# New slots for the last two halves and other passes over the integer weights in an attention block with a quantised FFN

## The chip, the cores and the metric

One core of a Trainium2 chip runs the whole program. The metric is the time of one execution in microseconds. Before the change it is 366.61, the median of three runs (365.11 to 366.79).

## The reference

A pre-layer-norm transformer block on x of shape (4, 512, 256) in bf16:

```python
x = x + attention(layernorm(x), W_qkv, b_qkv, W_out, b_out)     # 16 heads of 16, causal softmax
h = layernorm(x)
gate = silu(h @ ((wq_gate - 128) * s_gate).T)                    # 704 hidden columns, int32 weights
up = h @ ((wq_up - 128) * s_up).T
x = x + (gate * up) @ ((wq_down - 128) * s_down).T
```

The integer weights are float32 after the subtraction of 128; the output is float32.

## The kernel before, in words

There are 4 batches, 2 halves each, so 8 halves c = 0 to 7. Half 0 of a batch holds the query tiles 0 and 3 (128 rows each), half 1 the tiles 1 and 2. A unit m is one query tile for 4 heads: 8 units for each half, N = 64 in all. The causal mask makes a unit 128 to 512 keys wide.

Each engine runs its own list of instructions, written out by a loop over slots n (`for n in range(LAST)`, one on each engine), and they meet at semaphores. In slot n TensorE writes the scores of unit n (`scores`), ScalarE copies them from PSUM (`scores_to_sbuf`, L353) and takes the exponential of unit n-3 (`exponentials`, L361), VectorE finds the maximum of unit n-2, subtracts it (L587) and sums and divides unit n-5 (L596, L609); a DMA transposes the result, and in slot n+8 TensorE multiplies it by V (`head_products`, L800), which is called product m below. In the first slots ScalarE also normalises batch 1 and prepares the weights.

Once the 8 units of a half are done, its own chain follows, at the slots that `HALF_SLOT` gives, counted from slot 8c: `heads_out` (ScalarE copies the head outputs, L343), OT (TensorE transposes them, ScalarE copies), W (output projection, L751; ScalarE copies it, L333), `res` (two slots on VectorE: bias, residual sum, statistics L455, then the deviations by way of GpSimd), FT (transposition of the normalised rows, L757; ScalarE copies them to x1T, L335), `gate` (six slots, one for each hidden tile t: 12 matmuls of L815 into a PSUM bank, tanh on ScalarE L398, then `gated` L617 and `hid` L623 on VectorE), `down` (six slots, L828, four matmuls as the profile counts them) and `y` (L646, then the store). I write GU(c,t) for the 12 matmuls of gate and up. `gate_up` waits for the `hid` of the tile two before, since there are two banks. On ScalarE and VectorE the tanh comes one slot after GU, gated and hid two. Product 0 of a half waits until `heads_out` of the half before has freed its bank.

The lists are in order: within a slot TensorE does scores, OT/W/FT, GU, down, product.

The weights: the matmuls of L815 take each of the two matrices as a sum of three bf16 parts. `whole_weights` (ScalarE) writes the integers less 128 in float32 (L406, slot 0), casts that to part 0 (L413, slot 1); `rests` (VectorE, L631) subtracts the part from the whole; L413 in slot 4 casts part 1, VectorE subtracts again, and L413 in slot 7 casts part 2. For the down matrix ScalarE subtracts 128 (L415, L417, slot 6) and VectorE multiplies by the scale (L635, L637, slot 9).

Of the kernel before, what the change touches and what calls it, by code (L numbers as in the profile page):

```python
# [5 lines left out]
def preln_attention_ffn(nc, x, w_qkv, b_qk, b_v, w_out, b_out, wq_gate, wq_up, wq_down, s_gate, s_gate_rest,  # L6
# [15 lines left out]
    P = 128  # L22
# [28 lines left out]


    LAG_MAX, LAG_EXP, LAG_SUM, LAG_PV = 2, 3, 5, 8
    LAST = N + LAG_PV + 18

    def unit(m):

# [11 lines left out]
    for m in range(N):  # L69
# [7 lines left out]
    HALF_SLOT = {"heads_out": LAG_PV + 8, "OT": LAG_PV + 9, "W": LAG_PV + 10, "res": LAG_PV + 11, "FT": LAG_PV + 13,  # L77
                 "gate": LAG_PV + 14, "down": LAG_PV + 17, "y": LAG_PV + 24}
    LAG_GATE = 2
    KEYS_SLOT = {0: QKV_SLOT["K0"] + 2, 1: QKV_SLOT["K1"] + 3}  # L80
    MIX = [(-1, name, 0) for name in QKV]
    MIX += sorted([(U * b + QKV_SLOT[name], name, b + 1) for b in range(B - 1) for name in QKV] +
                  [(UH * c + HALF_SLOT[name], name, c) for c in range(C) for name in ("OT", "W", "FT")])
    USE = {(name, at): k for k, (_, name, at) in enumerate(MIX)}

    def mix_at(n):
# [2 lines left out]
    def half_at(n, name, steps=1):  # L89

        for c in range(C):
            k = n - UH * c - HALF_SLOT[name]
            if 0 <= k < steps:
                return c, k
        return None

    with ExitStack() as ctx:
# [6 lines left out]
        def sem(name):  # L104
            return ctx.enter_context(nc.semaphore(name))
# [214 lines left out]
        def _(act):  # L320
# [77 lines left out]
                nc.scalar.activation(tanh_g[0:HP[t], k % 2, :], gate_up_bank(c, t)[0:HP[t], 0, :], ACT.Tanh,  # L398
                                     scale=half_gate[0:HP[t], t:t + 1]).then_inc(tanh_done, 1)

            def whole_weights(n):
                for j, (src, whole, dst) in enumerate(((wg_i, wg_f, wg), (wu_i, wu_f, wu))):
                    if n == 0:
                        if j == 0:
                            act.wait_ge(in_ffn, 16 * 4)
                        nc.scalar.activation(whole, src[:, :, :], ACT.Copy, bias=-ZERO_POINT).then_inc(w_whole, 1)  # L406
                    for part, slot in enumerate((1, 4, 7)):
                        if n == slot:
                            if part == 0:
                                act.wait_ge(w_whole, j + 1)  # L410
                            else:
                                act.wait_ge(w_rest, 2 * (part - 1) + j + 1)
                            nc.scalar.copy(dst[:, part, :, :], whole).then_inc(w_whole, 1)  # L413
                if n == 6:
                    nc.scalar.activation(wd[:, 0:HT - 1, :], wd_i[:, 0:HT - 1, :], ACT.Copy,  # L415
                                         bias=-ZERO_POINT).then_inc(wd_whole, 1)
                    nc.scalar.activation(wd[0:HP[-1], HT - 1, :], wd_i[0:HP[-1], HT - 1, :], ACT.Copy,  # L417
                                         bias=-ZERO_POINT).then_inc(wd_whole, 1)
# [10 lines left out]
            for n in range(LAST):  # L429
                b, r = divmod(n, U)  # L430
                if n < N:
                    scores_to_sbuf(n)
                if half_at(n, "heads_out"):
                    heads_out(half_at(n, "heads_out")[0])
                if b < B - 1 and r == NORM1_SLOT + 2:
                    first_norm(b + 1, norm_scale)
                if half_at(n, "FT") and half_at(n, "FT")[0] < C - 1:
                    second_norm(half_at(n, "FT")[0], norm_scale)
                for name, at in mix_at(n):
                    mix_out(name, at)  # L440
                if half_at(n - 1, "gate", HT):
                    gate_tanh(*half_at(n - 1, "gate", HT))
                if 0 <= n - LAG_EXP < N:
                    exponentials(n - LAG_EXP)
                if b < B - 1 and r == NORM1_SLOT + 1:
                    first_norm(b + 1, norm_centre)
                if half_at(n + 1, "FT") and half_at(n + 1, "FT")[0] < C - 1:
                    second_norm(half_at(n + 1, "FT")[0], norm_centre)
                whole_weights(n)

        @block.vector
        def _(dve):
# [173 lines left out]

            def rests(part):

                for j, (rest, w) in enumerate(((wg_f, wg), (wu_f, wu))):
                    dve.wait_ge(w_whole, 2 * (part + 1) + j + 1)  # L630
                    nc.vector.tensor_tensor(rest, rest, w[:, part, :, :], ALU.subtract).then_inc(w_rest, 1)  # L631

            def scale_down():
                dve.wait_ge(wd_whole, 2)
                nc.vector.tensor_tensor(wd[:, 0:HT - 1, :], wd[:, 0:HT - 1, :],  # L635
                                        sdown[:, :].unsqueeze(1).to_broadcast([P, HT - 1, D]), ALU.mult).then_inc(wd_ready, 1)
                nc.vector.tensor_tensor(wd[0:HP[-1], HT - 1, :], wd[0:HP[-1], HT - 1, :], sdown[0:HP[-1], :],  # L637
                                        ALU.mult).then_inc(wd_ready, 1)

            def finish(c):  # L640
                b, i = divmod(c, 2)
# [21 lines left out]
                                    ALU.mult).then_inc(scales, 1)  # L663
            dve.wait_ge(scales, 16 * 5 + 4)
            dve.wait_ge(in_x, 16)
            for n in range(LAST):
                b, r = divmod(n, U)
                new, old = n - LAG_MAX, n - LAG_SUM
                has_new, has_old = 0 <= new < N, 0 <= old < N
                norm1 = r - NORM1_SLOT if b < B - 1 and NORM1_SLOT <= r < NORM1_SLOT + 2 else None  # L670
                res = half_at(n, "res", 2)
                gu = half_at(n - LAG_GATE, "gate", HT)
                if has_new:
                    maximum(new, 1)
# [24 lines left out]
                for name, at in mix_at(n - 1):  # L699
                    if name in QKV[1:] and n > 0:  # L700
                        bias_projection(name, at)
                if res:
                    second_norm(res[0], 0 if res[1] == 0 else 4)
                if has_old:
                    divide_by_sum(old, (0, 1))
                if has_new:
                    maximum(new, 4)
                if half_at(n, "y"):
                    finish(half_at(n, "y")[0])
                if norm1 == 1:  # L710
# [186 lines left out]
```

## Time and profile before

| | |
|---|---|
| median of 3 runs | 366.61 us (365.11 to 366.79) |
| the profiled execution | 365.08 us, of which its span 363.3 |
| VectorE busy | 320.7 us (88%) |
| ScalarE busy | 265.8 us (73%) |
| TensorE busy | 241.2 us (66%), granted clock 0.845 of 2.4 GHz on the mean |
| chain that ended last, by engine | VectorE 54%, ScalarE 22%, TensorE 16%, rest 8% |
| same chain, largest lines | L596 12%, L609 9%, L587 8%, L353 7%, L815 6%, L828 5% |

The busy shares are means over stages. The chain tells which engine sets the pace at which place, so it is to be read in order of time: ScalarE from 18 to about 57 us, VectorE with short pieces of ScalarE and TensorE at each change of batch until 325, TensorE from there to 360, then the last addition and the store.

### The profile page before, as it was taken

The numbers are of one execution on the slowest core, as the hardware profiler recorded it, in microseconds if no ns is written. First come the engines' busy times: TensorE is split into PE (matmuls) and PEld (weight loads), VectorE is DVE, ScalarE is ACT, GpSimd is POOL, SyncE is SP. The second block draws the span as 40 slices with busy tenths as digits, with TensorE's granted clock in tenths as the row PEclk, the third lists the DMA queues.
The fourth block names the chain that finished last, engine by engine and source line by source line (L and its number), as shares of the span: only waits on it lengthen the run. The fifth ranks groups of instructions, "written<-read, shape, count | busy, mean of one in ns | idle before, by whom it ended". The sixth has DMA issues, their size and how long they took to land.

```text
span 363.3 us, 6562 instructions
## 1 busy us (share of the span) xinstructions
PE 241.2 (66%) x2050; PEld 169.8 (47%) x2064; DVE 320.7 (88%) x1523; ACT 265.8 (73%) x475; POOL 15.2 (4%) x22
## 2 busy tenths in 40 slices
PE   0645454646249675948768785678587855679996
PEld 0312122424116564736546674456355644557874
DVE  5656999999998999998997999999989999993642
ACT  1499999985998987749989887857979678253220
POOL 6010000000100000001000000000000000000000
PEclk9975656675666998789969896999799989899999
DMA  6700044463444443424234443443545335443000
GB/s 185 266 20 1 18 81 80 81 117 71 91 74 83 80 80 63 91 48 104 55 62 79 110 80 70 94 102 61 73 73 103 72 60 101 94 82 76 0 31 29
DMA packets 93155, 28.55 MB, mean 79 GB/s; under 512 B 85888, under 2 KB 92608, under 8 KB 93120
## 3 DMA queue, kind: packets, MB, share of 16 engines
q1 hardware_dynamic: 92096, 27.87, 37.3%
q10 hardware_dynamic: 1024, 0.27, 0.4%
q8 instruction: 16, 0.26, 0.3%
q14 instruction: 19, 0.16, 0.1%
HBM read 4.00 MB, written 2.10 MB: 17 GB/s over the span
## 4 chain that ended last, share of the span: by engine, by line
DVE 54%; ACT 22%; PE 16%; issue 4%; DMA 1%; POOL 0%; SPq 0%; ACTq 0%; DVEq 0%
DVE folded_sum L596 12%; DVE probs L609 9%; DVE probs L587 8%; ACT probs L353 7%; PE ps_f L815 6%; PE ps_y L828 5%; DVE fold_b L573 3%; DVE hid L623 3%; DVE top L581 3%; ACT xn L374 3%; DVE gated L617 3%; ACT probs L361 3%; ACT centred L366 2%; DVE fold_c L576 2%; DVE stats L455 2%
## 5 line engine op out<-in xcount | busy, mean ns | idle before, releaser
L783 PE MATMUL ps_s<-k_alone,q_dense 128*128 128x128 bf16 (+3 forms) x254 | 69.9, 353 | 64.4 <-ACT probs L353 63.0
L353 ACT CAST probs<-ps_s 128x512 bf16<-128x512 f32 (+1 forms) x176 | 85.4, 559 | 33.9 <-PE ps_s L786 27.2
L361 ACT ACTIVATE probs<-probs 128x512 bf16<-128x512 bf16 (+1 forms) x64 | 82.0, 1281 | 6.2 <-DVE probs L587 5.7
L596 DVE SCALAR_TENSOR_TENSOR folded_sum<-probs 128x64 bf16<-128x64 bf16 (+3 forms) x256 | 67.3, 316 | 2.4 <-ACT probs L361 2.4
L783 PEld LDWEIGHTS ps_s<-k_alone,q_dense 128*128 128x128 bf16 x256 | 26.7, 110 | 91.2 <-ACT probs L353 80.0
L609 DVE TENSOR_SCALAR probs<-probs,rtotal 128x128 bf16<-128x128 bf16 (+3 forms) x256 | 64.2, 292 | 0.0
L815 PE MATMUL ps_f<-x1T,wg 128*128 128x256 bf16 (+1 forms) x288 | 42.9, 289 | 28.3 <-DVE hid L623 28.2
L828 PE MATMUL ps_y<-wd_i,hid 128*128 128x256 f32 (+1 forms) x192 | 56.6, 424 | 0.0
L587 DVE TENSOR_SCALAR probs<-probs,top 128x512 bf16<-128x512 bf16 (+2 forms) x192 | 47.9, 310 | 0.0
L815 PEld LDWEIGHTS ps_f<-x1T,wg 128*128 128x128 bf16 (+1 forms) x288 | 27.5, 105 | 40.5 <-DVE hid L623 34.4
L786 PE MATMUL ps_s<-mask,ident 128*128 128x128 bf16 x192 | 45.4, 246 | 0.3 <-issue 0.2
L815 PE MATMUL ps_f<-x1T,wu 128*128 128x256 bf16 (+1 forms) x288 | 42.0, 285 | 0.0
L828 PEld LDWEIGHTS ps_y<-wd_i,hid 128*128 128x128 f32 (+1 forms) x192 | 36.1, 207 | 7.3 <-issue 3.4
L398 ACT ACTIVATE tanh_g<-ps_f,half_gate 128x256 f32<-128x256 f32 (+1 forms) x48 | 24.0, 500 | 16.6 <-PE ps_f L815 16.6
L617 DVE SCALAR_TENSOR_TENSOR gated<-tanh_g,ps_f 128x256 f32<-128x256 f32 (+1 forms) x48 | 19.8, 412 | 16.9 <-ACT tanh_g L398 16.9
L800 PEld LDWEIGHTS ps_o<-v_all,probsT 128*128 128x128 bf16 x640 | 26.8, 102 | 12.4 <-issue 4.8
L815 PEld LDWEIGHTS ps_f<-x1T,wu 128*128 128x128 bf16 (+1 forms) x288 | 30.0, 104 | 4.0
L800 PE MATMUL ps_o<-v_all,probsT 128*128 128x16 bf16 x640 | 26.8, 173 | 2.1 <-ACT o_all L343 2.1
L298 POOL TENSOR_TENSOR dev<-veps,half 128x2 bf16<-128x2 bf16 (+1 forms) x12 | 9.9, 829 | 326.6 <-DVE minus_mean L471 326.6
L623 DVE SCALAR_TENSOR_TENSOR hid<-gated,both,ps_f 128x256 f32<-128x256 f32 (+1 forms) x48 | 22.6, 472 | 0.4
L786 PEld LDWEIGHTS ps_s<-mask,ident 128*128 128x128 bf16 x192 | 20.6, 107 | 0.8 <-issue 0.8
L390 ACT ACTIVATE probs<-probs,minus_top 128x128 bf16<-128x128 bf16 x64 | 20.9, 427 | 0.0
(89 smaller groups left out, 316.7 us busy)
## 6 DMA issues: line engine op xcount, KB each, us to landing
out<-y_out SPq DMA_DIRECT2D x8, 256.0 KB, 2.8
k_alone<-k_dense SPq DMA_DIRECT2D x64, 16.0 KB, 1.8
probsT<-probs SPq DMA_TRANSPOSE x64, 3.7
x_sb<-in_x SPq DMA_DIRECT2D x1, 768.0 KB, 8.9
wg_i<-in_wq_gate SPq DMA_DIRECT2D x1, 704.0 KB, 8.7
wu_i<-in_wq_up SPq DMA_DIRECT2D x1, 704.0 KB, 8.3
wd_i<-in_wq_down SPq DMA_DIRECT2D x1, 640.0 KB, 8.3
wqkv<-in_w_qkv SPq DMA_DIRECT2D x1, 384.0 KB, 6.4
```

The source lines that it names most:

```text
L353: nc.scalar.copy(unit_cols(m)[:, w * i:w * (i + 1)], ps_s[:, k % RING, 0:w]).then_inc(scores_out, 1)
L361: nc.scalar.activation(unit_cols(m), unit_cols(m), ACT.Exp, scale=SCALE).then_inc(exp_done, 1)
L587: done = nc.vector.tensor_scalar(v, v, top[:, m % U, h:h + 1], None, ALU.subtract)
L596: done = nc.vector.scalar_tensor_tensor(folded_sum[:, h, 0:w], v[:, 0:w], 1.0, v[:, w:2 * w], ALU.mult, ALU.add, accum_out=total[:, m % U, ...
L609: done = nc.vector.tensor_scalar(v, v, rtotal[:, m % U, h:h + 1], None, ALU.mult)
L617: nc.vector.scalar_tensor_tensor(gated[0:HP[t], k % 2, :], tanh_g[0:HP[t], k % 2, :], 1.0, gate_up_bank(c, t)[0:HP[t], 0, :], ALU.add, ALU ...
L623: nc.vector.scalar_tensor_tensor(hid[0:HP[t], c % 2, t, :], gated[0:HP[t], k % 2, :], both[0:HP[t], t:t + 1], gate_up_bank(c, t)[0:HP[t], ...
L783: done = nc.tensor.matmul(bank[:, w * j:w * (j + 1)], q_dense[:, b % 2, h // 8, P * qt:P * qt + P], k_alone[:, b % 2, h, 0:w], start=(qt > ...
L786: done = nc.tensor.matmul(bank[:, w * (j + 1) - P:w * (j + 1)], ident[:, :], mask[:, 0, :], start=False, stop=True)
L800: done = nc.tensor.matmul(ps_o[:, TILES[i].index(qt), f:f + HD], probsT[:, m % XQ, (qt + 1) * h + kb, :], v_all[:, QT * b + kb, f:f + HD], ...
L815: done = nc.tensor.matmul(gate_up_bank(c, t)[0:h, j, :], w[:, p // KT, p % KT, P * t:P * t + h], x1T[:, c % 2, p % KT, :], start=(p == 0), ...
L828: done = nc.tensor.matmul(ps_y[:, q, :], hid[0:h, c % 2, t, P * q:P * q + P], wd[0:h, t, :], start=(t == 0 and q == 0), stop=(t == HT - 1) ...
```

## The change

It has two parts.

**The slots of the last two halves.** Halves 6 and 7 get a table of their own. LAG_PV is 8 and N is 64.

| step | half 6 before | half 6 now | half 7 before | half 7 now |
|---|---|---|---|---|
| heads_out | 64 | 64 | 72 | 72 |
| OT | 65 | 64 | 73 | 73 |
| W | 66 | 65 | 74 | 74 |
| res | 67 | 66 | 75 | 75 |
| FT | 69 | 68 | 77 | 77 |
| gate | 70 | 68 | 78 | 77 |
| down | 73 | 71 | 81 | 80 |
| y | 80 | 78 | 88 | 86 |

**The weights.** ScalarE writes part 0 straight from the integers in bf16 (slot 0) and casts part 1 as before (slot 4); its passes of L413 in slots 1 and 7, L415 and L417 are gone. VectorE forms the first rest from the integers in one instruction (subtract 128, subtract part 0), writes the second rest straight as part 2 in bf16, and does the down matrix in one instruction (subtract 128, multiply). It now waits for the four weight loads ahead of its loop.

```diff
-    LAST = N + LAG_PV + 18
+    LAST = N + 23
...
+    LAST_SLOT = {C - 2: {"heads_out": N, "OT": N, "W": N + 1, "res": N + 2, "FT": N + 4, "gate": N + 4, "down": N + 7,
+                         "y": N + 14},
+                 C - 1: {"heads_out": N + 8, "OT": N + 9, "W": N + 10, "res": N + 11, "FT": N + 13, "gate": N + 13,
+                         "down": N + 16, "y": N + 22}}
...
+    def slot_of(c, name):
+        return LAST_SLOT[c][name] if c in LAST_SLOT else UH * c + HALF_SLOT[name]
...
-            def whole_weights(n):
-                for j, (src, whole, dst) in enumerate(((wg_i, wg_f, wg), (wu_i, wu_f, wu))):
+            def weight_parts(n):
+
+                for j, (src, rest, dst) in enumerate(((wg_i, wg_f, wg), (wu_i, wu_f, wu))):
                     if n == 0:
                         if j == 0:
                             act.wait_ge(in_ffn, 16 * 4)
-                        nc.scalar.activation(whole, src[:, :, :], ACT.Copy, bias=-ZERO_POINT).then_inc(w_whole, 1)
-                    for part, slot in enumerate((1, 4, 7)):
...
+                        nc.scalar.activation(dst[:, 0, :, :], src[:, :, :], ACT.Copy, bias=-ZERO_POINT).then_inc(w_parts, 1)
+                    if n == 4:
+                        act.wait_ge(w_rest, j + 1)
+                        nc.scalar.copy(dst[:, 1, :, :], rest).then_inc(w_parts, 1)
...
-                    dve.wait_ge(w_whole, 2 * (part + 1) + j + 1)
-                    nc.vector.tensor_tensor(rest, rest, w[:, part, :, :], ALU.subtract).then_inc(w_rest, 1)
+                for j, (src, rest, w) in enumerate(((wg_i, wg_f, wg), (wu_i, wu_f, wu))):
+                    dve.wait_ge(w_parts, 2 * part + j + 1)
+                    if part == 0:
+                        nc.vector.scalar_tensor_tensor(rest, src[:, :, :], -ZERO_POINT, w[:, 0, :, :], ALU.add,
+                                                       ALU.subtract).then_inc(w_rest, 1)
+                    else:
+                        nc.vector.tensor_tensor(w[:, 2, :, :], rest, w[:, 1, :, :], ALU.subtract).then_inc(w_rest, 1)
...
+                nc.vector.scalar_tensor_tensor(wd[:, 0:HT - 1, :], wd_i[:, 0:HT - 1, :], -ZERO_POINT,
+                                               sdown[:, :].unsqueeze(1).to_broadcast([P, HT - 1, D]), ALU.add,
+                                               ALU.mult).then_inc(wd_ready, 1)
...
             dve.wait_ge(in_x, 16)
+            dve.wait_ge(in_ffn, 16 * 4)
```

**First place: ScalarE, slots 0 to 2.** Before:

```order
L353 CAST probs<-ps_s 128x512
L406 ACTIVATE wg_i<-wg_i 128x1408
L406 ACTIVATE wu_i<-wu_i 128x1408
L353 CAST probs<-ps_s 128x512 x4
L366 ACTIVATE centred<-x_sb,minus_mean 128x256 x4
L413 CAST wg<-wg_i 128x1408
L413 CAST wu<-wu_i 128x1408
L353 CAST probs<-ps_s 128x512
```

Now:

```order
L363 CAST probs<-ps_s 128x512
L417 ACTIVATE wg<-wg_i 128x1408
L417 ACTIVATE wu<-wu_i 128x1408
L363 CAST probs<-ps_s 128x512 x4
L376 ACTIVATE centred<-x_sb,minus_mean 128x256 x4
L363 CAST probs<-ps_s 128x512
```

The two casts ahead of the copy of unit 2 are gone (L353 is L363 now, L413 was the casts).

**Second place: TensorE from product 61 to the output transposition of half 7 before, and from GU(6,1) to product 63 now.** `ps_f` is GU, `ps_y` down, `ps_o` a product (x8 for units of even number, x12 for odd), `ps_x<-ident` OT or FT. Before:

```order
L800 MATMUL ps_o<-v_all,probsT 128x16 x12
L815 MATMUL ps_f<-x1T,wg 128x256 x6
L815 MATMUL ps_f<-x1T,wu 128x256 x6
L828 MATMUL ps_y<-wd_i,hid 128x256 x2
L800 MATMUL ps_o<-v_all,probsT 128x16 x8
L815 MATMUL ps_f<-x1T,wg 128x256 x6
L815 MATMUL ps_f<-x1T,wu 128x256 x6
L800 MATMUL ps_o<-v_all,probsT 128x16 x12
L815 MATMUL ps_f<-x1T,wg 128x256 x6
L815 MATMUL ps_f<-x1T,wu 128x256 x6
L757 MATMUL ps_x<-ident,o_all 128x128 x4
```

Now:

```order
L823 MATMUL ps_f<-x1T,wg 128x256 x6
L823 MATMUL ps_f<-x1T,wu 128x256 x6
L836 MATMUL ps_y<-wd_i,hid 128x256 x2
L807 MATMUL ps_o<-v_all,probsT 128x16 x12
L823 MATMUL ps_f<-x1T,wg 128x256 x6
L823 MATMUL ps_f<-x1T,wu 128x256 x6
L836 MATMUL ps_y<-wd_i,hid 128x256 x2
L807 MATMUL ps_o<-v_all,probsT 128x16 x8
L823 MATMUL ps_f<-x1T,wg 128x256 x6
L823 MATMUL ps_f<-x1T,wu 128x256 x6
L836 MATMUL ps_y<-wd_i,hid 128x256 x2
L807 MATMUL ps_o<-v_all,probsT 128x16 x12
```

Product 63 (x12; the fourth row from the end before, the last row now) stood behind GU(6,0) and GU(6,1); it now stands behind GU(6,0) to GU(6,3) and the first down step of half 6.

**Third place: TensorE around the second transposition (FT) of half 7.** Before:

```order
L828 MATMUL ps_y<-wd_i,hid 128x256 x2
L751 MATMUL ps_x<-wout,oT 128x256 x4
L815 MATMUL ps_f<-x1T,wg 128x256 x6
L815 MATMUL ps_f<-x1T,wu 128x256 x6
L828 MATMUL ps_y<-wd_i,hid 128x256 x2
L815 MATMUL ps_f<-x1T,wg 64x256 x6
L815 MATMUL ps_f<-x1T,wu 64x256 x6
L828 MATMUL ps_y<-wd_i,hid 128x256 x4
L757 MATMUL ps_x<-ident,xn 128x128 x4
L828 MATMUL ps_y<-wd_i,hid 128x256 x2
```

Now:

```order
L823 MATMUL ps_f<-x1T,wg 64x256 x6
L823 MATMUL ps_f<-x1T,wu 64x256 x6
L836 MATMUL ps_y<-wd_i,hid 128x256 x2
L758 MATMUL ps_x<-wout,oT 128x256 x4
L836 MATMUL ps_y<-wd_i,hid 128x256 x6
L764 MATMUL ps_x<-ident,xn 128x128 x4
L823 MATMUL ps_f<-x1T,wg 128x256 x6
L823 MATMUL ps_f<-x1T,wu 128x256 x6
```

Between the projection W and FT there stood two GU and three down steps, and one down step behind FT; now three down steps stand between them, and GU(7,0) follows FT directly.

## Rows read from the trace of the kernel before

**Rows 1.** Busy time by stretch: us, busy us (count) of PE, PEld, DVE, ACT, POOL; clock, DMA, GB/s.

```profile
18.00:58.00 40.00, 18.78 (x85) 8.12 (x84) 31.68 (x121) 39.08 (x63) 1.01 (x1) 0.64 0.22 41
58.00:98.00 40.00, 19.95 (x192) 12.38 (x194) 39.79 (x211) 33.73 (x57) 1.11 (x1) 0.63 0.40 78
...
330.00:360.00 30.00, 29.16 (x218) 23.12 (x216) 14.68 (x42) 7.72 (x16) 0.73 (x1) 1.00 0.06 21
```

**Rows 2.** Timeline of ScalarE, head: start, duration (us), engine, line, operation, tiles, count.

```profile
24.94 1.38 ACT L413 CAST wg<-wg_i 128x1408 bf16<-128x1408 f32 x1
...
27.46 0.61 ACT L353 CAST probs<-ps_s 128x512 bf16<-128x512 f32 x1
...
47.36 1.27 ACT L415 ACTIVATE wd_i<-wd_i 128x1280 f32<-128x1280 int32 x1
...
48.83 2.01 ACT L353 CAST probs<-ps_s 128x512 bf16<-128x512 f32 x4
```

**Rows 3.** Timeline of VectorE, head, with the idle time ahead of a row.

```profile
26.35 1.63 DVE L631 TENSOR_TENSOR wg_i<-wg_i,wg 128x1408 f32<-128x1408 f32 x1 [1.69 <-ACT wg L413]
...
51.67 0.35 DVE L550 TENSOR_SCALAR k_dense<-k_dense,bias_qk 128x512 bf16<-128x512 bf16 x1 [0.38 <-ACT k_dense L338]
...
57.48 0.35 DVE L550 TENSOR_SCALAR q_dense<-q_dense,bias_qk 128x512 bf16<-128x512 bf16 x1 [0.57 <-ACT q_dense L338]
```

**Rows 4.** Groups by line and form, VectorE: busy us, mean ns of one, idle us before.

```profile
L596 DVE SCALAR_TENSOR_TENSOR folded_sum<-probs 128x256 bf16<-128x256 bf16 x64 | 23.2, 416 | 0.0
...
L596 DVE SCALAR_TENSOR_TENSOR folded_sum<-probs 128x64 bf16<-128x64 bf16 x64 | 10.4, 216 | 2.4 <-ACT probs L361 2.4
```

**Rows 5.** Timeline of VectorE, end: the statistics of half 6.

```profile
321.86 0.72 DVE L455 BATCH_NORM_STATS2 stats<-x_sb 128x6 f32<-128x256 bf16 x2
```

**Rows 6.** Timeline of TensorE, end.

```profile
324.30 0.45 PE L800 MATMUL ps_o<-v_all,probsT 128*128 128x16 bf16 x12
...
327.27 0.38 PE L757 MATMUL ps_x<-ident,xn 128*128 128x128 bf16 x4 [1.37 <-ACT xn L374]
...
331.39 0.81 PE L815 MATMUL ps_f<-x1T,wg 128*128 128x256 bf16 x6
...
332.70 0.45 PE L800 MATMUL ps_o<-v_all,probsT 128*128 128x16 bf16 x12
333.00 0.82 PE L815 MATMUL ps_f<-x1T,wg 128*128 128x256 bf16 x6
...
336.49 1.03 PE L828 MATMUL ps_y<-wd_i,hid 128*128 128x256 f32 x4
337.36 0.60 PE L751 MATMUL ps_x<-wout,oT 128*128 128x256 bf16 x4
...
343.50 0.38 PE L757 MATMUL ps_x<-ident,xn 128*128 128x128 bf16 x4
...
344.64 0.82 PE L815 MATMUL ps_f<-x1T,wg 128*128 128x256 bf16 x6
...
346.04 1.13 PE L828 MATMUL ps_y<-wd_i,hid 64*128 64x256 f32 x4
347.10 0.83 PE L815 MATMUL ps_f<-x1T,wg 128*128 128x256 bf16 x6
...
350.12 0.83 PE L815 MATMUL ps_f<-x1T,wg 128*128 128x256 bf16 x6 [0.23 <-DVE hid L623]
...
354.58 0.84 PE L815 MATMUL ps_f<-x1T,wg 128*64 128x256 bf16 x6
...
356.00 3.92 PE L828 MATMUL ps_y<-wd_i,hid 128*128 128x256 f32 x16
```

**Rows 7.** Timeline of ScalarE, end: the projection of half 7 copied.

```profile
338.00 0.58 ACT L333 CAST p_sb<-ps_x 128x512 bf16<-128x512 f32 x1 [2.30 <-PE ps_x L751]
```

**Rows 8.** Timeline of TensorE around 258 us.

```profile
257.95 0.39 PE L783 MATMUL ps_s<-k_alone,q_dense 128*128 128x512 bf16 x1 [2.51 <-ACT probs L353]
```

**Rows 9.** Busy time by stretch behind that place.

```profile
258.40:265.10 6.70, 4.81 (x33) 3.63 (x33) 6.67 (x35) 5.28 (x12) 0.00 (x0) 0.50 0.40 78
```

More of the change, by code:

```diff
@@ L79, in preln_attention_ffn @@
     LAG_GATE = 2
+    LAST_SLOT = {C - 2: {"heads_out": N, "OT": N, "W": N + 1, "res": N + 2, "FT": N + 4, "gate": N + 4, "down": N + 7,
+                         "y": N + 14},
+                 C - 1: {"heads_out": N + 8, "OT": N + 9, "W": N + 10, "res": N + 11, "FT": N + 13, "gate": N + 13,
+                         "down": N + 16, "y": N + 22}}
+    CHAIN = ("OT", "W", "FT")
+    def slot_of(c, name):
+        return LAST_SLOT[c][name] if c in LAST_SLOT else UH * c + HALF_SLOT[name]
     KEYS_SLOT = {0: QKV_SLOT["K0"] + 2, 1: QKV_SLOT["K1"] + 3}
@@ L82, in preln_attention_ffn @@
     MIX += sorted([(U * b + QKV_SLOT[name], name, b + 1) for b in range(B - 1) for name in QKV] +
-                  [(UH * c + HALF_SLOT[name], name, c) for c in range(C) for name in ("OT", "W", "FT")])
+                  [(slot_of(c, name), name, c) for c in range(C) for name in CHAIN],
+                  key=lambda use: (use[0], use[1] in CHAIN and CHAIN.index(use[1])))
     USE = {(name, at): k for k, (_, name, at) in enumerate(MIX)}
@@ L91, in half_at @@
         for c in range(C):
-            k = n - UH * c - HALF_SLOT[name]
+            k = n - slot_of(c, name)
             if 0 <= k < steps:
@@ L203, in preln_attention_ffn @@
         scales = sem("scales")
-        w_whole = sem("w_whole")
+        w_parts = sem("w_parts")
         w_rest = sem("w_rest")
-        wd_whole = sem("wd_whole")
         wd_ready = sem("wd_ready")
@@ L405, in whole_weights @@
                             act.wait_ge(in_ffn, 16 * 4)
-                        nc.scalar.activation(whole, src[:, :, :], ACT.Copy, bias=-ZERO_POINT).then_inc(w_whole, 1)
-                    for part, slot in enumerate((1, 4, 7)):
[L408 to L418, printed above, removed]
+                        nc.scalar.activation(dst[:, 0, :, :], src[:, :, :], ACT.Copy, bias=-ZERO_POINT).then_inc(w_parts, 1)
+                    if n == 4:
+                        act.wait_ge(w_rest, j + 1)
+                        nc.scalar.copy(dst[:, 1, :, :], rest).then_inc(w_parts, 1)
             act.dma_start(bias_qk[:, :], b_qk).then_inc(in_bias, 16)
@@ L448, in _ @@
                     second_norm(half_at(n + 1, "FT")[0], norm_centre)
-                whole_weights(n)
+                weight_parts(n)
         @block.vector
@@ L627, in rests @@
             def rests(part):
-                for j, (rest, w) in enumerate(((wg_f, wg), (wu_f, wu))):
-                    dve.wait_ge(w_whole, 2 * (part + 1) + j + 1)
-                    nc.vector.tensor_tensor(rest, rest, w[:, part, :, :], ALU.subtract).then_inc(w_rest, 1)
-            def scale_down():
[L634 to L638, printed above, removed]
+                for j, (src, rest, w) in enumerate(((wg_i, wg_f, wg), (wu_i, wu_f, wu))):
[5 more added lines that the diff above has]
+                        nc.vector.tensor_tensor(w[:, 2, :, :], rest, w[:, 1, :, :], ALU.subtract).then_inc(w_rest, 1)
+            def scale_down():
+                nc.vector.scalar_tensor_tensor(wd[:, 0:HT - 1, :], wd_i[:, 0:HT - 1, :], -ZERO_POINT,
+                                               sdown[:, :].unsqueeze(1).to_broadcast([P, HT - 1, D]), ALU.add,
+                                               ALU.mult).then_inc(wd_ready, 1)
+                nc.vector.scalar_tensor_tensor(wd[0:HP[-1], HT - 1, :], wd_i[0:HP[-1], HT - 1, :], -ZERO_POINT,
+                                               sdown[0:HP[-1], :], ALU.add, ALU.mult).then_inc(wd_ready, 1)
             def finish(c):
@@ L807, in gate_up @@
                 if k == 0:
-                    pe.wait_ge(w_whole, 8)
+                    pe.wait_ge(w_parts, 4)
+                    pe.wait_ge(w_rest, 4)
                 if t == 0:
```

## Prediction

> **What bounds the kernel now.** I read the busy time by stretch first, then the chain of waits in order of time, then the timelines of the stretches that the change touches.
>
> From 18 to 58 us ScalarE is busy 39.08 of 40.00 us and VectorE 31.68 [rows 1]: the head is ScalarE's. From 58 to 98 us VectorE is busy 39.79 of 40 [rows 1], and but for short pieces at each change of batch it stays so until 325 us. From 330 to 360 us TensorE is busy 29.16 of 30 [rows 1]: the tail is TensorE's, and there an instruction put earlier on its list puts another one later. So the two parts of the change are priced apart: the weights by what ScalarE's list loses before 58 us, the slots by a replay of TensorE's list from 325 us on. The sum is made against the profiled execution, 365.08 us (span 363.3); the median of the three runs is 1.53 higher.
>
> **The head, removed from ScalarE.** The two casts of slot 1 take from 24.94 to 27.46, 2.52 us [rows 2], and ScalarE waits for nothing there. VectorE's first subtraction had been idle 1.69 us for the first of them [rows 3]; now its input is ready by 21.5, when the slot 0 pass ends, so it doesn't hold ScalarE's second cast up. Everything on both engines up to the down matrix comes 2.52 us sooner. The down pass goes from 47.36 to 48.83, 1.47 us [rows 2], so ScalarE is 3.99 ahead. Here the pace passes to VectorE: it had waited 0.38 us for the key copy at 51.67 and 0.57 for the query copy at 57.48 [rows 3], and its lead can grow by those alone: 2.52 + 0.38 + 0.6 = 3.5 us (the 0.6 with the small gap that goes with it). The last two casts, another 2.5 us of ScalarE, come after it has left the path: they are worth nothing.
>
> **The head, added to VectorE.** No instruction more, but three change their form. The first rest was a tensor-tensor of 1408 float32 columns at 1.63 us [rows 3]. Now it is a scalar-tensor-tensor with an int32 operand, which no row shows at this size. Nearest rows: that operation takes 416 ns for 256 bf16 columns and 216 for 64 [rows 4], 1.04 ns a column, so 1408 give 1.6 us. I take no difference. Upper bound: two passes instead of one for gate, up and down, 2 x 1.6 + 1.9, some 5 us; lower bound nothing, since the tensor-tensor already runs at that rate a column. Part 2 in bf16 instead of float32 halves the bytes written and keeps the float32 inputs: nothing. The new wait for the weight loads at the head of VectorE's loop: ScalarE waits for the same semaphore in slot 0 and starts without idle time, and VectorE has an idle microsecond for GpSimd right behind it; nothing. If the loads came 1 us later, it would cost what exceeds that cover, for the statistics of batch 1 and the maxima behind them.
>
> From 58 us on VectorE is nearly without gaps, so the lead is kept: **head -3.5** (bounds -4.0 and +1.5).
>
> **The tail, replayed** in the times of the profile before, with durations of the rows. GU is 1.31 us (331.39 to 332.70), a down step 0.87 (336.49 to 337.36), the one of 64 rows 1.06 (346.04 to 347.10), the GU of 64 columns 1.42 (354.58 to 356.00), a product 0.30 (332.70 to 333.00) or, for eight matmuls, 0.2 [rows 6].
>
> (a) Half 6's residual and statistics stand one slot earlier. The statistics were at 321.86 [rows 5] and FT at 327.27, with TensorE idle 1.37 us before it [rows 6]: a chain of 5.4 us. They now stand at about 319.2, so FT could start at 324.6. But they now precede `hid` of two tiles of half 5, GU(5,4) and GU(5,5) move back with it, and product 59, at 324.30 [rows 6], comes about 0.9 later: FT at 325.5, 1.8 us sooner. I charge nothing to VectorE, which does the same work to the last division (326.95 in both).
>
> (b) From FT of half 6 to product 63 it took 5.43 us (327.27 to 332.70 [rows 6]). Now GU(6,0) follows FT directly and waits for the copy x1T, which the down step had covered; at the end of the program that distance is 1.14 (343.50 to 344.64 [rows 6]), without the down step's share 1.05. Then: four GU, of them one with a 64-row step behind it (1.40, as 344.64 to 346.04), 5.33; three down steps 2.61 and the 64-row one 1.06; products 60, 61, 62 0.7. Sum 10.75: product 63 at 336.3, **3.6 us later** although its input is there by 331.
>
> (c) From product 63 to FT of half 7: 10.80 us before (332.70 to 343.50). Now GU(6,4) and a down step hold OT until 338.8; GU(6,5) and another hold W until 341.3. From ScalarE's copy of W to FT it took 5.50 (338.00 [rows 7] to 343.50); one of two pairs of `gated` and `hid` between goes, which gives back 0.3, since the other part lay behind GpSimd's power. The copy is 0.64 behind W (337.36 to 338.00), so FT is at 341.3 + 0.64 + 5.2 = 347.15, **3.65 later** than 343.50. TensorE has only three down steps left in between; it runs dry at about 345.3 and idles 1.9 us.
>
> (d) GU(7,0) follows at 348.2 instead of 344.64, for the x1T copy stands bare again. (e) From there to the last four down steps it took 11.36 (344.64 to 356.00). The 64-row step and the slower GU ahead of it are behind us now (1.15 less); the wait for `hid` (0.23 and its neighbours before, [rows 6]) stays about equal: 10.2. Last down steps at 358.4 instead of 356.0: **tail +2.4** (bounds: 0, if my slots overstate what product 63 waits for; +3.5, if `hid` comes later than I have it).
>
> What (c) and (d) do to the clock: the rows show one place like it. TensorE idled 2.51 us before 257.95 [rows 8], did one score matmul and idled again, and from 258.4 to 265.1 the granted clock was 0.50, the 1.2 GHz level [rows 9]. Yet the 1.37 us of idling ahead of 327.27 [rows 6] left it at 1.00 from 330 us on [rows 1], and the bubble lies between these two cases, so I put no cost into the sum. [...]
>
> **Sum:** -3.5 + 2.4 = -1.1. On the profiled execution 365.08 - 1.1 = 364.0; on the median 366.61 - 1.1, **365.5 us**. About 0.5%, 1.8 us, is what a measurement of this kernel can tell from no change.
>
> **Rivals.**
> 1. *The tail costs nothing or gains.* If product 63 is not what half 7 waits for, the earlier FT of half 6 shifts all behind it: between 0 and -1.8. For it: TensorE had idled 1.37 us ahead of FT [rows 6], which the new table takes away. Against: TensorE's work is the same, 29.16 of 30 us busy [rows 1], and OT needs product 63. Time 366.6 - 3.5 - 0 to 1.8: 361.3 to 363.1. Chance 0.20.
> 2. *The clock falls in the bubble (slower side).* Place: 345.3 to 348.2 in the times above, FT alone in it. At 1.2 GHz a GU takes twice its 1.31 us. A low stretch of half the length of [rows 9] costs 1.6: 367.1. One of the whole 6.7 us costs about 3: 368.5, slower than before. It decides the sign from some 2.2 us of low clock on, and the measurable slowdown from 5.8. For it [rows 8, 9]; against it, TensorE comes to the bubble from 15 us of dense work, which it had not at 258. Chance 0.20, of it 0.08 for the long one.
> 3. *The head gives nothing.* If the new form with an int32 operand takes two passes, VectorE gets up to 5 us more, its wait of 1.69 [rows 3] covering none of it: -3.5 + 5 + 2.4, 370.5. The slope of [rows 4] speaks against it. Chance 0.05.
>
> **The numbers.** Forecast 0.50, rivals 0.20, 0.20 and 0.05; 0.05 for things in the middle, such as another pattern of the clock. Faster by over 0.5% is below 364.8: rival 1 and a good tenth of the forecast's own spread, 0.27. Slower is above 368.4: the long form of rival 2, rival 3 and the rest, 0.14. Same 0.59. The range from 362.4 to 368.2 takes in the forecast with a head of -4.0 to -2.5 and a tail of +1 to +3.5, the short form of rival 2 and half of rival 1.
>
> **What would show it.** Right: ScalarE with slack before 58 us and VectorE's row 57.48 at about 54; the float32 rest on VectorE at 1.6 us; product 63 at 332.8 in absolute time (336.3 less 3.5), later behind FT of half 6 than before by over 5 us; an idle stretch of about 2 us on TensorE ahead of FT of half 7. Wrong: product 63 less than 8 us behind FT of half 6, no such idle stretch, a lead at 58 us far from 3.5, or a granted clock of 0.50 after 340.

## The result

| | before | after |
|---|---|---|
| median of 20 runs | 366.67 us (364.96 to 369.32) | 367.81 us (366.35 to 370.41) |
| ratio | | 1.0045 (95%: 1.0024 to 1.0066) |
| profiled execution, span | 365.08, 363.3 us | 370.12, 368.3 us |
| ScalarE, VectorE, TensorE busy | 265.8, 320.7, 241.2 us | 259.5, 321.2, 248.7 us |

The change makes the kernel slower, by 0.2 to 0.7%: 1.1 us by the medians, 1.65 by the ratio. The forecast was a gain of 1.1 us; the time lies inside the forecast range and on the other side of no change. The profiled execution is one of the long ones, 2.3 us above the median of its kernel, so its trace shows where time goes and the medians say how much.

The page of the changed kernel, busy time of the engines and the share of the chain that ended last by engine:

```profile
PE 248.7 (68%) x2050; PEld 174.2 (47%) x2064; DVE 321.2 (87%) x1523; ACT 259.5 (70%) x469; POOL 15.2 (4%) x22
...
DVE 55%; PE 17%; ACT 15%; issue 10%; DMA 2%; POOL 1%; SPq 0%; POOLq 0%; ACTq 0%; DVEq 0%
```

ScalarE has lost 6.3 us of work and 7 points of the chain. TensorE has the same 2050 matmuls and is busy 7.5 us longer: a matmul takes longer at the lower clock (six matmuls of GU take 1.28 us to the start of the next ones at a granted clock of 0.50, and 0.66 us at 1.00), and the granted clock fell from 0.845 to 0.822 in the mean.

**The head.** Timeline of ScalarE, changed kernel, to be held against [rows 2]:

```profile
19.39 0.58 ACT L363 CAST probs<-ps_s 128x512 bf16<-128x512 f32 x1 [2.49 <-PE ps_s L790]
...
25.92 0.60 ACT L363 CAST probs<-ps_s 128x512 bf16<-128x512 f32 x1
```

The copy of unit 2 follows the centring directly: 25.92 instead of 27.46. ScalarE started a microsecond late in this execution (its first copy at 19.39 waited 2.49 us for the scores, and those for the first keys' DMA), so the step is worth 2.5 us as forecast and 1.54 of it is seen here. Timeline of VectorE, same kernel, against [rows 3]:

```profile
25.55 1.62 DVE L634 SCALAR_TENSOR_TENSOR wg_i<-wg_i,wg 128x1408 f32<-128x1408 int32 x1
...
52.84 1.48 DVE L640 SCALAR_TENSOR_TENSOR wd_i<-wd_i,sdown 128x1280 f32<-128x1280 int32 x1
...
54.85 0.33 DVE L552 TENSOR_SCALAR q_dense<-q_dense,bias_qk 128x512 bf16<-128x512 bf16 x1
```

The last row stood at 57.48. No wait stands before any of the three, the new form costs 1.62 us (1.63 before) and 1.48 (1.48 before), and the lead is 2.63 us behind a start that was 1 us late.

**The tail.** Timeline of TensorE, changed kernel, against [rows 6]:

```profile
318.46 0.83 PE L823 MATMUL ps_f<-x1T,wg 128*128 128x256 bf16 x6 [2.17 <-DVE hid L625]
...
325.17 0.38 PE L764 MATMUL ps_x<-ident,xn 128*128 128x128 bf16 x4
326.23 0.83 PE L823 MATMUL ps_f<-x1T,wg 128*128 128x256 bf16 x6 [0.68 <-ACT x1T L345]
...
335.95 0.45 PE L807 MATMUL ps_o<-v_all,probsT 128*128 128x16 bf16 x12
...
341.14 0.60 PE L758 MATMUL ps_x<-wout,oT 128*128 128x256 bf16 x4
...
347.07 0.58 PE L764 MATMUL ps_x<-ident,xn 128*128 128x128 bf16 x4 [1.99 <-DVE xn L490]
348.33 1.46 PE L823 MATMUL ps_f<-x1T,wg 128*128 128x256 bf16 x6 [0.68 <-ACT x1T L345]
...
353.42 0.82 PE L823 MATMUL ps_f<-x1T,wg 128*128 128x256 bf16 x6
...
361.01 3.92 PE L836 MATMUL ps_y<-wd_i,hid 128*128 128x256 f32 x16
```

FT of half 6 to product 63: 10.8 us where it had been 5.4. An idle stretch of 1.99 us ahead of FT of half 7 and 0.68 us behind it, where there had been none. And then the first two GU of half 7 take 5.09 us (348.33 to 353.42), where 2.6 is the rate of the others. The busy time by stretch says why (after the length and the five engines comes the granted clock; the first three rows overlap):

```profile
345.00:348.00 3.00, 0.66 (x5) 0.35 (x4) 1.99 (x10) 0.31 (x1) 0.73 (x1) 0.76 0.00 0
346.00:346.50 0.50, 0.00 (x0) 0.00 (x0) 0.23 (x2) 0.00 (x0) 0.13 (x1) 1.00 0.00 0
347.00:347.50 0.50, 0.43 (x4) 0.35 (x4) 0.50 (x1) 0.00 (x0) 0.00 (x0) 0.50 0.00 0
348.30:353.40 5.10, 5.07 (x24) 3.60 (x25) 0.90 (x2) 0.47 (x1) 0.00 (x0) 0.50 0.16 55
353.40:361.00 7.60, 7.37 (x58) 5.93 (x55) 3.61 (x8) 1.89 (x4) 0.00 (x0) 1.00 0.00 0
```

TensorE was busy 0.66 of 3 us. The clock fell to 0.50, its 1.2 GHz level, between 346.50 and 347.00, inside the idle stretch, and it came back to 1.00 only when the first two GU were through, some 6.8 us later.

There is a second such place ahead of it. With half 6's projection W and its residual one slot earlier, W no longer stands ahead of GU(5,4) and `hid` of a tile of half 5 comes 0.67 us later (by the last maximum), and TensorE idles 2.17 us there (first row of the timeline), where the kernel before idled 1.04. Behind it the clock is low too; the kernel before had 1.00 throughout from 313 to 327:

```profile
320.00:322.00 2.00, 2.00 (x8) 1.40 (x6) 2.00 (x16) 0.80 (x2) 0.35 (x1) 0.50 0.31 62
```

A yardstick that leaves out everything ahead of the tail is the distance from VectorE's last maximum (unit 63) to the last four down steps. It is used below: 314.93 to 356.00, 41.07 us, before; 314.18 to 361.01, 46.83 us, now.

**In between.** VectorE's maxima of the same unit in both traces (times in us):

| unit | before | after | lead |
|---|---|---|---|
| 8 | 62.35 | 59.70 | 2.65 |
| 36 | 188.73 | 185.90 | 2.83 |
| 38 | 199.17 | 198.24 | 0.93 |
| 63 | 314.93 | 314.18 | 0.75 |

VectorE's lead is kept for 120 us and 1.9 us of it goes in one place, the change of batch between 170 and 198. There the chain of waits of the changed kernel has GU at the low rate, and the busy time by stretch has the granted clock of the kernel before and of the changed one:

```profile
172.23 2.41 PE ps_f L823 x12
174.64 1.71 PE ps_y L836 x4
...
172.00:176.00 4.00, 2.12 (x22) 1.60 (x20) 4.00 (x20) 4.00 (x7) 0.00 (x0) 1.00 0.43 82
...
172.00:176.00 4.00, 4.00 (x21) 3.03 (x19) 4.00 (x22) 3.82 (x9) 0.00 (x0) 0.57 0.20 39
```

Twelve matmuls of 64 columns at 2.41 us where 1.42 is the full rate. ScalarE's next copy waited 1.33 us for TensorE behind them (177.18, against 178.60 before, so of ScalarE's lead 1.42 us was left), and a second low stretch followed behind 183, as it did in the kernel before. VectorE had work in stock and shows the loss only behind unit 36.

### The profile page after: what moved, and what is told of

Read it like the earlier page. It is cut to its first block, busy times and chain, and to the rows that moved or that the text cites. A ratio compares the mean times of both kernels' runs of the same rounds, so it can differ in the third digit from the quotient of the medians.

```text
span 368.3 us, 6556 instructions
## 1 busy us (share of the span) xinstructions
PE 248.7 (68%) x2050; PEld 174.2 (47%) x2064; DVE 321.2 (87%) x1523; ACT 259.5 (70%) x469; POOL 15.2 (4%) x22
## 4 chain that ended last, share of the span: by engine, by line
DVE 55%; PE 17%; ACT 15%; issue 10%; DMA 2%; POOL 1%; SPq 0%; POOLq 0%; ACTq 0%; DVEq 0%
DVE folded_sum L598 12%; DVE probs L611 9%; DVE probs L589 8%; PE ps_f L823 7%; ACT probs L363 5%; PE ps_y L836 4%; DVE fold_b L575 3%; DVE top L583 3%; ACT xn L384 3%; DVE hid L625 3%; DVE gated L619 2%; DVE fold_c L578 2%; DVE stats L457 2%; ACT centred L376 2%; PE ps_s L790 2%
## 5 line engine op out<-in xcount | busy, mean ns | idle before, releaser
L363 ACT CAST probs<-ps_s 128x512 bf16<-128x512 f32 (+1 forms) x176 | 85.2, 557 | 37.3 <-PE ps_s L793 27.4
L790 PE MATMUL ps_s<-k_alone,q_dense 128*128 128x128 bf16 (+3 forms) x254 | 71.8, 361 | 58.7 <-ACT probs L363 57.5
L823 PE MATMUL ps_f<-x1T,wg 128*128 128x256 bf16 (+1 forms) x288 | 45.4, 301 | 27.9 <-DVE hid L625 26.5
L836 PE MATMUL ps_y<-wd_i,hid 128*128 128x256 f32 (+1 forms) x192 | 57.7, 431 | 0.5 <-DVE hid L625 0.5
L823 PEld LDWEIGHTS ps_f<-x1T,wg 128*128 128x128 bf16 (+1 forms) x288 | 28.4, 109 | 40.4 <-DVE hid L625 32.1
L793 PE MATMUL ps_s<-mask,ident 128*128 128x128 bf16 x192 | 46.5, 250 | 0.3 <-issue 0.2
L823 PE MATMUL ps_f<-x1T,wu 128*128 128x256 bf16 (+1 forms) x288 | 44.6, 297 | 0.0
L836 PEld LDWEIGHTS ps_y<-wd_i,hid 128*128 128x128 f32 (+1 forms) x192 | 37.1, 213 | 8.5 <-issue 3.4
L823 PEld LDWEIGHTS ps_f<-x1T,wu 128*128 128x128 bf16 (+1 forms) x288 | 31.5, 109 | 5.4
L598 DVE DVE_READ_ACCUMULATOR folded_sum<-probs 128x1 bf16 x256 | 21.5, 84 | 0.0
```

The source lines that it names most:

```text
L363: nc.scalar.copy(unit_cols(m)[:, w * i:w * (i + 1)], ps_s[:, k % RING, 0:w]).then_inc(scores_out, 1)
L598: done = nc.vector.scalar_tensor_tensor(folded_sum[:, h, 0:w], v[:, 0:w], 1.0, v[:, w:2 * w], ALU.mult, ALU.add, accum_out=total[:, m % U, ...
L790: done = nc.tensor.matmul(bank[:, w * j:w * (j + 1)], q_dense[:, b % 2, h // 8, P * qt:P * qt + P], k_alone[:, b % 2, h, 0:w], start=(qt > ...
L793: done = nc.tensor.matmul(bank[:, w * (j + 1) - P:w * (j + 1)], ident[:, :], mask[:, 0, :], start=False, stop=True)
L836: done = nc.tensor.matmul(ps_y[:, q, :], hid[0:h, c % 2, t, P * q:P * q + P], wd[0:h, t, :], start=(t == 0 and q == 0), stop=(t == HT - 1) ...
```

## The experiments

Two theories at first. **A, the order:** the loss sits in the tail, in product 63 behind four GU, in the idle stretch that this opens, and in the clock that falls there; the weight passes are a gain. **B:** the lead of the head is taken back on its way whatever the tail does, and the new slots cost little. Each kernel was timed against the kernel before in five rounds.

**Weights alone.** The changed kernel with `LAST_SLOT` empty:

```diff
-    LAST = N + 23
+    LAST = N + LAG_PV + 18
...
-    LAST_SLOT = {C - 2: {"heads_out": N, "OT": N, "W": N + 1, "res": N + 2, "FT": N + 4, "gate": N + 4, "down": N + 7,
...
+    LAST_SLOT = {}
```

> The changed weight passes with the slots of before. Theory A (the loss sits in the tail's order, the weight passes gain what ScalarE's list loses before 58 us, less what the TensorE clock takes back at later batch changes): 363.5 to 365.5, some 2 to 3 us below before; a row of VectorE near 58 us about 2.6 to 3.5 earlier, and the last product at 332.7 less what is left of that. Theory B (the lead of the head is taken back on the way whatever the tail does, so the change is slower through the weights or their phase): within 0.7 us of before, 366 to 367.4.

Measured 362.42 us against 366.38, ratio 0.990 (0.986 to 0.994), 1.1 us below the expected range. The passes are a gain of 4 us, and B falls. In its profile the lead is 3.55 us at unit 8 and 4.23 at unit 63, the yardstick 41.11 us, that of the kernel before.

**Slots alone.** The kernel before with the new table, `slot_of` and `LAST = N + 23`:

> The new slots with the weight passes of before. Theory A: all of the loss is here, +3.5 to +5.5 us on before (370 to 372): product 63 some 3.5 to 4 us later after the last maximum than before, an idle stretch of 2 us ahead of the second transposition of half 7, and in most runs a granted clock of 0.50 behind it, which is 2.5 of the 5 us. Theory B: +1 to +2 us, about what the whole change costs.

Measured 372.29 us, ratio 1.017 (1.014 to 1.020), 5.9 us slower; yardstick 46.76, as in the whole change. The two parts together give 0.990 x 1.017 = 1.006, inside the interval of the whole change (1.0024 to 1.0066): they add up.

**The clock kept up.** Ten matmuls into a bank of the scores that is no longer used; what they write is not read:

```diff
+                if n == N + 13:
+                    pe.wait_ge(scores_out, bank0[N])
+                    for _ in range(8):
+                        nc.tensor.matmul(ps_s[:, 0, :], ident[:, :], mask[:, :, :].rearrange("p h k -> p (h k)"),
+                                         start=True, stop=True)
                 for name, at in mix_at(n):
                     mix_in(name, at)
+                if n == N + 13:
+                    for _ in range(2):
+                        nc.tensor.matmul(ps_s[:, 0, :], ident[:, :], mask[:, :, :].rearrange("p h k -> p (h k)"),
+                                         start=True, stop=True)
```

> The changed kernel with ten dummy matmuls of 512 columns into a free bank of the scores in the idle stretch of TensorE around the second transposition of half 7 (eight ahead of it, two behind); what they write is not read. Theory A: the clock stays at 1.00 behind the bubble, GU(7,0) and GU(7,1) take 1.3 us each and not 2.5, and the time is 1.5 to 2.5 us below the changed kernel (365.3 to 366.3), at about before. Theory B, in which the clock there doesn't matter: as the changed kernel, 367.8, or up to 0.5 above it for the work that was added.

Measured 365.52 us, ratio 0.9985 (0.9961 to 1.0008): 2.3 us below the changed kernel's median. Timeline of TensorE and busy time by stretch:

```profile
343.06 1.90 PE L855 MATMUL ps_s<-mask,ident 128*128 128x512 bf16 x8
345.11 0.38 PE L764 MATMUL ps_x<-ident,xn 128*128 128x128 bf16 x4 [0.15 <-DVE xn L490]
345.33 0.59 PE L861 MATMUL ps_s<-mask,ident 128*128 128x512 bf16 x2
346.17 0.83 PE L823 MATMUL ps_f<-x1T,wg 128*128 128x256 bf16 x6 [0.25 <-ACT x1T L345]
...
349.20 0.83 PE L823 MATMUL ps_f<-x1T,wg 128*128 128x256 bf16 x6 [0.23 <-DVE hid L625]
```

```profile
346.00:361.00 15.00, 13.90 (x96) 11.08 (x96) 6.06 (x13) 2.97 (x7) 0.00 (x0) 1.00 0.06 19
```

The bubble is filled with work that no one needs, FT stands where it stood without it (32.90 us behind the last maximum, 32.89 in the change) and GU(7,0) 0.2 us sooner, the clock stays at 1.00, and the yardstick falls from 46.83 to 44.18. So 2.65 of the tail's 5.8 us are the clock in this bubble. The other 3.1 are the order, together with the low stretch behind GU(5,4), which this kernel still has (0.50 from 318 to 320). The Trainium skill (TensorE: Matmul & The Clock Gate, What's actually happening) has it that the throttled state is the default and activity releases it; this pair of traces agrees, with 0.50 behind 0.66 us of work in 3 and 1.00 with the stretch filled.

**Which half's slots.** The table for half 6 alone, and for half 7 alone. First:

```diff
-    LAST = N + 23
+    LAST = N + 26
...
-                 C - 1: {"heads_out": N + 8, "OT": N + 9, "W": N + 10, "res": N + 11, "FT": N + 13, "gate": N + 13,
-                         "down": N + 16, "y": N + 22}}
```

That is half 6 alone. For half 7 alone the other entry goes:

```diff
-    LAST_SLOT = {C - 2: {"heads_out": N, "OT": N, "W": N + 1, "res": N + 2, "FT": N + 4, "gate": N + 4, "down": N + 7,
-                         "y": N + 14},
```

> New weight passes and the new slots for half 6 alone; half 7 at its slots of before (OT 73, FT 77, gate 78, down 81, y 88). If it is half 6's gate and down steps ahead of product 63 that cost (theory A, order), product 63 is late here too and the time is that of the changed kernel less what the spare slot of half 7 gives: 366 to 368, with the idle stretch and often the low clock. If both halves' slots are needed for the loss (theory C, the missing spare slot of half 7), about the kernel with the old slots: 362.4 to 363.5.

> New weight passes and the new slots for half 7 alone (gate 77, down 80, y 86); half 6 at its slots of before. Theory A: product 63 and FT of half 7 where the old slots have them, only the copy x1T is uncovered and the last down step of half 6 goes elsewhere: 362 to 363.5. Theory C: most of the loss, 365 to 367.

Half 6 alone 367.47 us, ratio 1.002 (0.9997 to 1.0046), yardstick 46.75, the same 1.99 us idle stretch. Half 7 alone 363.72, ratio 0.990 (0.987 to 0.993), 0.2 above the expected range, yardstick 41.49. So all of the loss that the ratios can tell comes with half 6: its gate and down steps, two slots earlier, stand ahead of product 63. The missing spare slot of half 7 costs 0.4 us by the yardstick, the bare x1T copy (TensorE idles 0.68 us ahead of GU(7,0)); the ratio, that of weights alone, does not show it. Theory C, that both halves' slots are needed for the loss, falls. TensorE with half 6's new slots alone:

```profile
333.43 0.45 PE L804 MATMUL ps_o<-v_all,probsT 128*128 128x16 bf16 x12
...
344.55 0.59 PE L761 MATMUL ps_x<-ident,xn 128*128 128x128 bf16 x4 [1.99 <-DVE xn L487]
345.82 1.46 PE L820 MATMUL ps_f<-x1T,wg 128*128 128x256 bf16 x6 [0.68 <-ACT x1T L342]
```

**Half 7's chain earlier.** Products of slots 69 to 71 ahead of gate and down, half 7's steps one slot earlier up to FT:

```diff
+                if n > N + 4 and n - LAG_PV < N:
+                    head_products(n - LAG_PV)
                 if half_at(n, "gate", HT):
...
-                 C - 1: {"heads_out": N + 8, "OT": N + 9, "W": N + 10, "res": N + 11, "FT": N + 13, "gate": N + 13,
+                 C - 1: {"heads_out": N + 8, "OT": N + 8, "W": N + 9, "res": N + 10, "FT": N + 12, "gate": N + 13,
```

> The changed kernel with product m of slots 69 to 71 ahead of gate, up and down of its slot, and with OT, W, residual and FT of half 7 one slot earlier (72, 73, 74, 76), gate 77 as in the change, so that the last down step of half 6 covers the copy x1T. Theory A: product 63 comes 2.2 us earlier, FT of half 7 2.5 to 3, the idle stretch ahead of it shrinks below 0.8 us and the clock stays up: 362 to 363.5. Theory B: not below 366.5, since TensorE's work is the same and the loss was not in this order.

Measured 364.74 us, ratio 0.997 (0.994 to 0.9993), 3.1 us below the changed kernel, and less than expected. Product 63 came 2.2 us sooner by the yardstick's start (19.60 us behind the last maximum, 21.77 in the change), but the idle stretch was still 1.33 us and the clock fell behind it all the same:

```profile
341.70 0.38 PE L764 MATMUL ps_x<-ident,xn 128*128 128x128 bf16 x4 [1.33 <-DVE xn L490]
342.01 1.13 PE L836 MATMUL ps_y<-wd_i,hid 64*128 64x256 f32 x4
343.07 1.26 PE L823 MATMUL ps_f<-x1T,wg 128*128 128x256 bf16 x6
344.12 1.49 PE L823 MATMUL ps_f<-x1T,wu 128*128 128x256 bf16 x6
```

My expectation had failed in the cover: W to FT is a chain of 6.15 us (335.55 to 341.70), and what stood between them on TensorE, GU(6,5) and three down steps, is 1.33 us short of it.

**A tail by the replay.** Half 6's FT at 68 as in the change, its gate one slot later (69, down 72), half 7 and the products as in the kernel above:

```diff
-    LAST_SLOT = {C - 2: {"heads_out": N, "OT": N, "W": N + 1, "res": N + 2, "FT": N + 4, "gate": N + 4, "down": N + 7,
+    LAST_SLOT = {C - 2: {"heads_out": N, "OT": N, "W": N + 1, "res": N + 2, "FT": N + 4, "gate": N + 5, "down": N + 8,
```

> New weight passes; half 6 with its FT at 68 as in the change but gate at 69 and down at 72, half 7 with OT 72, W 73, residual 74, FT 76, gate 77, down 80; products 61 to 63 ahead of gate and down in their slots. By a replay of TensorE's list product 63 stands behind two GU as before the change, OT and W of half 7 come 1.4 us earlier, and down steps cover both x1T copies: 360.5 to 361.8, 1 to 2 us below the kernel with the old slots (362.4). If that list is bound by TensorE's work alone (rival), 362.4 unchanged; if the clock falls again as in the kernel with half 7 one slot earlier, 363 to 365.

Measured 362.43 us, ratio 0.987 (0.984 to 0.990), above the expected 360.5 to 361.8, and beside weights alone (0.990) no difference that the intervals part. Its yardstick is 39.78 us, 1.3 below 41.11, as the replay had it, but its lead at unit 63 was 2.65 where weights alone had 4.23: in that execution a later start (ScalarE's first copy at 19.06, not 18.49) took 0.57 us of it and the changes of batch 1.0. So both ran again on one chip:

> The new weight passes with the old slots, again, beside the kernel of the next run on the same chip. Both theories of the tail: 362 to 363.5, from the last maximum to the last down steps 41.1 us.

> The rearranged tail again. From the last maximum (VectorE, unit 63) to the last four down steps it took 39.8 us against 41.1 with the old slots, so if the clock in the middle falls alike in both, this is 1.0 to 1.5 us below the kernel beside it (361 to 362). If that lead is eaten by the clock at the batch changes in most runs, the two are equal within 0.5 us.

Weights alone 362.92, ratio 0.9875 (0.9842 to 0.9908); the new tail **361.47**, ratio 0.9841 (0.9814 to 0.9868). The tail is 1.5 us faster by the medians, with intervals that still overlap; the leads at unit 63 were 3.18 and 3.43 us. The yardsticks were 42.30 (weights alone, 1.2 more than in the first run of the same kernel) and 40.45. The 1.2 us are the clock again: from 310 to 316 it was 0.50 in the second execution, and 1.00 over the same stretch of the first (309 to 315), so a yardstick compares two orders only where the clock was alike. From product 63 on it was, and there weights alone took 23.31 and 23.33 us, the new tail 22.67 both times. It is the fastest kernel of the study. That its order is better is shown for these 0.65 us; the rest of the 1.5 is not clear of noise by the medians.

**The first cast alone.** The kernel before with part 0 written straight from the integers and the first rest in one instruction, slots 6 and 7 as before:

```diff
-                        nc.scalar.activation(whole, src[:, :, :], ACT.Copy, bias=-ZERO_POINT).then_inc(w_whole, 1)
+                        nc.scalar.activation(dst[:, 0, :, :], src[:, :, :], ACT.Copy, bias=-ZERO_POINT).then_inc(w_whole, 1)
-                    for part, slot in enumerate((1, 4, 7)):
+                    for part, slot in ((1, 4), (2, 7)):
```

> The kernel before with part 0 of gate and up written straight from the integers and the first rest in one instruction, nothing else: the casts of slot 1 go, the passes of slots 6 and 7 stay. My step: 2.5 us of the head's 3.5 are here, so 363.3 to 364.8, and the passes of slots 6 and 7 hold the rest. Rival: the second half of the head's gain (slots 6 and 7) is as large or larger, then this gives 1 to 2 us only, 364.8 to 366.

Measured 364.47 us, ratio 0.994 (0.991 to 0.997), 2.2 us below before; the lead at unit 10 is 1.95 us where weights alone had 3.55. ScalarE's first copy of scores started at 18.98 here, at 18.49 in weights alone and at 18.41 before. With that taken out, slot 1's casts are worth 2.52 us and the passes of slots 6 and 7 another 1.11; I had 2.5 and 1.0. Counted in this way, the lead at unit 10 is 3.61 to 3.64 us in all nine profiles that have the new passes, the changed kernel's among them.

The yardstick for all of them (times in us from the timelines of VectorE and TensorE):

| kernel | last maximum | product 63 | FT half 7 | last downs | first to last |
|---|---|---|---|---|---|
| before | 314.93 | 332.70 | 343.50 | 356.00 | 41.07 |
| weights alone | 310.70 | 328.50 | 339.30 | 351.81 | 41.11 |
| half 7's slots | 310.55 | 328.33 | 339.14 | 352.04 | 41.49 |
| the change | 314.18 | 335.95 | 347.07 | 361.01 | 46.83 |
| slots alone | 316.88 | 338.74 | 349.86 | 363.64 | 46.76 |
| half 6's slots | 311.63 | 333.43 | 344.55 | 358.38 | 46.75 |
| clock kept up | 312.21 | 333.99 | 345.11 | 356.39 | 44.18 |
| half 7 earlier | 311.06 | 330.66 | 341.70 | 354.95 | 43.89 |
| new tail | 312.28 | 329.39 | 339.56 | 352.06 | 39.78 |
| first cast alone | 312.31 | 330.07 | 340.88 | 353.39 | 41.08 |
| weights alone, second run | 311.75 | 330.72 | 341.54 | 354.05 | 42.30 |
| new tail, second run | 311.50 | 329.28 | 339.44 | 351.95 | 40.45 |

## Why the prediction was right or wrong

- **What bounds the kernel, and where:** right. ScalarE in the head, VectorE behind it, TensorE's list in the tail; the two parts priced apart do add up (0.990 and 1.017 give 1.006).
- **Head -3.5:** right in mechanism and in size: the lead at unit 10, with the start taken out, is 3.6 us, of which the first casts are 2.5 (2.2 by the medians). Weights alone give more by the medians, -4.0 us on one chip and -4.9 on another; in the first profile the rest came at the changes of batch. The new form of instruction costs what the old did; rival 3 falls.
- **"From 58 us on the lead is kept":** held about for weights alone (3.55 to 4.23 us, and 3.34 to 3.18 in the second run); not so in the profiled execution of the change, which lost 1.9 us to the low clock in one change of batch. Slots alone lost 1.7 us between units 33 and 38, the kernel with the clock kept up 0.6, half 6's slots and weights alone nothing, with the same code there, so I take it for the chance of an execution. That is argued from single profiles, and stays open.
- **Tail, steps (a) to (e), +2.4:** right in mechanism and somewhat small. FT of half 6 straight behind product 59, bare x1T copy, product 63 behind four GU, idle stretch of 1.9 us (1.99), all came. Product 63 was 4.0 us late by the last maximum (forecast 3.6), FT of half 7 4.3 (3.65), and the tail as a whole 3.1 us with the clock kept up in the bubble. The mis-sized term is (a): FT of half 6 came 1.35 us sooner, not 1.8. Steps (b), 10.78 us for 10.75, and (e), 10.22 with the clock kept up for 10.2, were right. What (a) left out is the idle stretch of 2.17 us ahead of GU(5,4) and the low clock behind it: the new tail's first execution had no such stretch there, and its FT stood 10.59 us behind the last maximum, which is the forecast's place (325.5 less 314.93), where six profiles with the stretch have 10.99 to 11.08. That these 0.4 us are the clock is read from one profile against six.
- **The step that failed:** "so I put no cost into the sum" for the clock in the bubble. It fell in all three profiles that have this stretch (the change, slots alone, half 6's slots), and took 2.65 us. What came is the long form of rival 2: the clock was low for 6.8 us, which the prediction priced at about 3 us and gave a chance of 0.08, against 0.20 for the rival as a whole. It held 15 us of dense work ahead of the bubble for a reason against it. That reason was none: the clock fell behind 15 us of dense work, and it stayed up when only the bubble was filled. With rival 2's mechanism at its measured price the sum would have been -3.5 + 2.4 + 2.65, 1.5 us slower; the result is 1.1 by the medians and 1.65 by the ratio. That it meets so well is in part luck, since weights alone gained 0.5 us and more beyond the 3.5, and the rest of the tail cost 0.7 more than its 2.4.
- **Rival 1** (the tail costs nothing) falls: the kernel is 5.4 us slower than with the old slots.

## What to carry to other kernels

Spare slots in a list are not spare when the engine is busy: moving a step forward on a saturated engine moves a critical one back, so replay that engine's list and look where the last input of the last stage lands. Then look whether the replay opens an idle stretch on TensorE ahead of a dense stage, and charge the clock for it at its full price, here 2.65 us: in this tail each of the nine stretches of 1.99 or 2.17 us was followed by the low clock. And time the two parts of a change apart: here a gain of 4 us was hidden under a loss of nearly 6.

## What the runs showed of the hardware

In the three profiles that have the bubble ahead of FT of half 7 (1.99 us of idling, four transpositions, 0.68 us of idling), the granted clock fell to 0.50 within the first idle stretch, 1.2 to 1.5 us after TensorE had stopped, and stayed there for about 6.8 us, although TensorE had been busy for 15 us ahead of it with one gap of 0.48 us. The idle stretch of 2.17 us ahead of GU(5,4) was followed by 0.50 in all six profiles that have it. One of 1.33 us ahead of FT of half 7 was followed by it too (busy time by stretch, half 7 earlier):

```profile
341.70:343.00 1.30, 1.30 (x8) 0.87 (x8) 0.00 (x0) 0.59 (x1) 0.00 (x0) 1.00 0.00 0
343.00:346.00 3.00, 3.00 (x16) 2.16 (x16) 0.69 (x1) 0.35 (x1) 0.00 (x0) 0.55 0.28 89
```

while 1.37 us ahead of FT of half 6 [rows 6] was not. The length of a stretch does not settle it: in the kernel before, TensorE idled 1.88 us ahead of 174.19 and the clock was 1.00 from 168 to 178; at the same place in the changed kernel it idled 1.96 us, and the clock was 0.57 in the mean from 172 to 176. In the kernel with half 7 earlier the clock fell 1.6 us after TensorE was busy again, and behind the 2.17 us ahead of GU(5,4) of the changed kernel 0.8 us after (318.46 to about 319.3), so the first row in which it is low can lie behind the idle one. And executions of one kernel spread over 4 us (366.35 to 370.41 for the change); the longer ones have the lower mean clock in most cases, 0.808 to 0.822 for the eight above 369 us against 0.821 to 0.839 for those below 368.
